# VectorE's second reading of a bank, two steps later in its order

### What is the reference?

```python
x = x + self_attention(layernorm(x), Wq_down, Wk_down, Wv_down, Wq_up_c, ..., Wc)
x = x + cross_attention(layernorm(x), ctx, ctx, mask, w_q, b_q, w_k, b_k, w_v, b_v, w_o, b_o)
x = x + experts(layernorm(x), router_w, router_b, w1, b1, w2, b2)

# in both attentions, for each of 16 heads
scores = einsum('bhqd,bhkd->bhqk', q, k) * scale
att = softmax(where(mask, scores, -inf))
y = einsum('bhqk,bhkd->bhqd', att, v)
```

### Which lines change?

Each step whose bank ScalarE reads before VectorE gets a second entry, `rest`, two places later (at the same place for `xt` of the first two turns). VectorE does its part of the step at `rest` and passes over the step itself; TensorE and ScalarE do their parts where they did. `FREED`, which turns "this step's bank is free" into a count of VectorE's semaphore, is numbered in VectorE's new order. No arithmetic is changed.

```diff
--- before.py
+++ after.py
@@ -64,6 +64,11 @@
 def by_scalar(s):
 
     return s[0] == "xt3" or (s[0] in ("qk", "v") and is_cross(s[1]) and (s[0] == "v" or s[2] == 0))
+
+
+def second_reader(s):
+
+    return high_first(s) and not by_scalar(s)
 
 
 def program():
@@ -128,6 +133,10 @@
     put(base + 2 * SPAN + 39, "bo")
     put(base + SPAN + 1, "key", 0)
     put(base + 2 * SPAN + 1, "key", 1)
+    for u in list(at):
+        for s in at[u]:
+            if s[0] in M_KINDS and second_reader(s):
+                put(u + (0 if s[0] == "xt" and s[1] < 2 else 2), "rest", *s)
 
     return [s for u in sorted(at) for s in sorted(at[u], key=lambda s: ORDER.get(s[0], len(ORDER)))]
 
@@ -145,7 +154,9 @@
 M = ordinals(STEPS, lambda s: s[0] in M_KINDS)
 BY_M = sorted(M, key=M.get)
 HI = ordinals(STEPS, high_first)
-FREED = ordinals(STEPS, lambda s: s[0] in M_KINDS and not by_scalar(s))
+
+FREED = ordinals([s[1:] if s[0] == "rest" else s for s in STEPS if not (s[0] in M_KINDS and second_reader(s))],
+                 lambda s: s[0] in M_KINDS and not by_scalar(s))
 PO = ordinals(STEPS, pooled)
 
 
@@ -895,7 +906,10 @@
                             nc.vector.tensor_tensor_reduce(out=bank, in0=bank, in1=tri[:, S - keys:S], scale=1.0, scalar=-3.0e38,
                                                            op0=ALU.add, op1=ALU.max,
                                                            accum_out=mx[:, g % 2, at:at + 1]).then_inc(max_done, 1)
-                    if kind not in M_KINDS or by_scalar(s):
+                    if kind == "rest":
+                        s = s[1:]
+                        kind = s[0]
+                    elif kind not in M_KINDS or high_first(s):
                         continue
                     bank = m_bank(s)
                     dve.wait_ge(m_ready, M[s] + 1)
@@ -988,9 +1002,9 @@
                 last.then_inc(prep_lo, 1)
 
             first = STEPS.index(("ln", 0)) + 1
-            second = STEPS.index(("xt", 0, 1)) + 1
+            second = STEPS.index(("rest", "xt", 0, 1)) + 1
             third = STEPS.index(("qk", 0, 1, 1)) + 1
-            fourth = STEPS.index(("xt", 1, 1)) + 1
+            fourth = STEPS.index(("rest", "xt", 1, 1)) + 1
             nc.vector.memset(ones, 1.0)
             run(STEPS[:first])
```

### What did one profiled run look like?

How to read it: one execution, slowest core, us unless ns; L and a number is a source line. 1 busy time by engine, 2 the same in 40 slices (tenths; PEclk the granted TensorE clock), 3 DMA queues, 4 the chain that set the end, 5 groups by cost and what they waited for, 6 DMA issues and landing times. The chain is left out here.

```text
span 1293.7 us, 21922 instructions
## 1 busy us (share of the span) xinstructions
PE 1144.6 (88%) x7616; PEld 683.2 (53%) x7616; DVE 969.7 (75%) x2633; ACT 713.2 (55%) x1429; POOL 530.1 (41%) x728
## 2 busy tenths in 40 slices
PE   5699999999999999999999999999996218999994
PEld 2454545555455554544445454545333217888984
DVE  6678788788888778888888887878861577666551
ACT  6035555545555556676767676666773104565561
POOL 4656375654758443434242424240212003454332
PEclk9669899899999999999999999999999558999997
DMA  5551533515335243342525252415110504454322
GB/s 169 114 116 33 117 85 80 115 35 131 84 99 126 91 115 98 102 100 81 116 66 116 66 115 67 99 54 112 34 42 25 185 4 164 111 112 119 98 26 25
DMA packets 89330, 117.94 MB, mean 91 GB/s; under 512 B 12065, under 2 KB 59105, under 8 KB 89090
## 3 DMA queue, kind: packets, MB, share of 16 engines
q1 hardware_dynamic: 83074, 107.97, 32.5%
q0 software_dynamic: 6144, 8.52, 4.0%
HBM read 48.63 MB, written 16.91 MB: 51 GB/s over the span
## 5 line engine op out<-in xcount | busy, mean ns | idle before, releaser
L785 ACT ACTIVATE probs<-ps_st 128x512 f32<-128x512 f32 (+3 forms) x1024 | 476.5, 518 | 269.6 <-PE ps_st L618 265.6
L638 PE MATMUL ps_p<-kst,qst 63*128 63x512 f32 (+3 forms) x1024 | 383.5, 436 | 9.7 <-DVE mx L895 8.0
L618 PE MATMUL ps_st<-qst,kst 64*128 64x512 f32 (+3 forms) x1024 | 360.1, 419 | 9.2 <-ACT probs L785 8.4
L893 DVE TENSOR_REDUCE mx<-ps_p 128x1 f32<-128x512 f32 x512 | 322.3, 681 | 43.0 <-PE ps_p L638 42.2
L618 PEld LDWEIGHTS ps_st<-qst,kst 64*128 64x128 f32 x1024 | 165.9, 187 | 261.7 <-ACT probs L785 199.9
L895 DVE CUSTOM_DVE_ANT_0 ps_p<-ps_p,tri 128x128 f32<-128x128 f32 (+3 forms) x512 | 238.1, 515 | 13.7 <-PE ps_p L638 12.6
L599 PE MATMUL ps_o<-probs,vals 128*32 128x512 f32 (+3 forms) x2048 | 234.4, 530 | 14.6 <-POOL probs L508 14.6
L638 PEld LDWEIGHTS ps_p<-kst,qst 63*128 63x128 f32 x1024 | 172.5, 189 | 35.3 <-DVE mx L895 15.8
L450 POOL TENSOR_SCALAR lnw<-mv 128x4 f32<-128x4 f32 x24 | 5.1, 211 | 337.1 <-DVE mv L879 337.0
L508 POOL TENSOR_SCALAR_AFFINE_SELECT probs<-probs 128x512 f32<-128x512 f32 x128 | 79.2, 635 | 85.9 <-ACT probs L785 85.5
L1278 PE MATMUL moe_ps_y<-moe_w,moe_hid_h 128*128 128x256 f32 x512 | 94.6, 283 | 0.0
(11 more groups left out here) (224 smaller groups left out, 1893.5 us busy)
## 6 DMA issues: line engine op xcount, KB each, us to landing
qst<-qk_h SPq DMA_DIRECT2D x64, 256.0 KB, 4.7
kst<-qk_h SPq DMA_DIRECT2D x64, 256.0 KB, 4.9
qst<-qk_l SPq DMA_DIRECT2D x32, 256.0 KB, 5.4
kst<-qk_l SPq DMA_DIRECT2D x32, 256.0 KB, 4.9
moe_w1r<-in_w_dram SPq DMA_DIRECT2D x8, 1024.0 KB, 5.0
moe_w2r<-in_w_dram SPq DMA_DIRECT2D x8, 1024.0 KB, 9.9
xin<-in_x_dram SPq DMA_DIRECT2D x8, 512.0 KB, 4.1
xres<-in_x_dram SPq DMA_DIRECT2D x8, 512.0 KB, 3.9
```

The costliest lines, as they stand in the source:

```text
L618: last = nc.tensor.matmul(out, kst[rows, t % 2, pair, kt * P:(kt + 1) * P], qst[rows, t % 2, pair, lo:S], start=True, stop=not masked)
L638: last = nc.tensor.matmul(ps_p1[:, i % 3, 0:keys], qst[rows, t % 2, pair, qt * P:(qt + 1) * P], kst[rows, t % 2, pair, 0:keys], start=True ...
L785: nc.scalar.activation(probs[:, kt, j, 0:n], ps_st[:, i % 2, 0:n], ACT.Exp, scale=float(DH) ** -0.5).then_inc(exp_done, 1)
L893: nc.vector.tensor_reduce(mx[:, g % 2, at:at + 1], bank, AX.X, ALU.max).then_inc(max_done, 1)
```

### How fast was the old version?

| What | Before |
|---|---|
| median of 3 runs | 1292.88 us |
| the profiled execution | 1295.45 us |
| its span | 1293.7 us |
| mean granted TensorE clock | 0.939 |
| TensorE busy | 1144.6 us (88%) |
| VectorE busy | 969.7 us (75%) |
| ScalarE busy | 713.2 us (55%) |
| GpSimd busy | 530.1 us (41%) |
| TensorE busy from 60 to 480 us (self attention) | 395.93 of 420 us |
| TensorE busy from 480 to 950 us (cross attention) | 460.11 of 470 us |

### Faster or slower?

The kernel now needs 1.3% less time.

| What | Before | After |
|---|---|---|
| median of 4 runs | 1291.07 us (1288.27 to 1294.58) | 1276.01 us (1270.53 to 1279.03) |
| ratio to before | | 0.9869, 95% interval 0.9846 to 0.9893 |
| the profiled execution, its span | 1295.45 us, 1293.7 us | 1277.17 us, 1275.4 us |
| mean granted TensorE clock of that execution | 0.939 | 0.936 |
| TensorE busy | 1144.6 us | 1129.0 us |

The change made the kernel faster by 1.3%. Two executions of the last kernel under "The experiments" were over 1.5% longer than its fastest and are left out of the comparisons. All engines did the same work before and after; TensorE's busy time fell by 15.6 us. The scores for the maxima alone fell from 383.5 to 369.5 us with the same 1024 instructions and no higher granted clock, so time in which a matmul stands still counts in part as busy.

A forecast was written before the change was run, and what follows sets the result against it. TensorE's own order was taken to bound the kernel between 60 and 950 us, VectorE only in spots. 1293 us less 13 us of maxima bank waits plus 3 us of new waits gave 1283 us, range 1273 to 1293 us.

The forecast's parts named there:

- What bounds the kernel: Between 60 and 950 us TensorE's own order bounds, ScalarE's exponentials come next, VectorE only in spots; bank waits cost 25.3 us.
- The main cause: At 80 second-reader steps VectorE idles 47.8 us for ScalarE's copy, then subtracts, with finished maxima scores behind it.
- The step that failed: TensorE's maxima bank waits: 80% of 25.3 us vanish, about 20 us, of which two thirds, 13 us, shorten the kernel.
- The discount of a third: Only two thirds of the removed maxima bank waits counted, 13 us, as some lie beside waits for an exponential.
- The new waits: Three of five kinds of moved step have their bank retaken four steps later: about 0.1 us for some 40, 3 us.
- the first term: Gain from fewer TensorE waits for maxima banks between 60 and 950 us, put at 13 us.
- the second: Cost of new waits where banks of moved steps are taken again, put at 3 us.
- The strongest way to the other side: Late projection banks hold TensorE 0.4 us at 40 retakings (16 us), only 8 us regained: about 1301 us; chance of slower 0.08.

The follow-up runs named there:

- the last kernel under "The experiments": The changed kernel with only the 32 xt steps moved, ot and cross keys left in place: 1277.83 and 1294.77 us in the two runs used, no ratio on record.

### Why was the prediction right in its direction and too small in its size?

**What bounds the kernel: right.** I had said that TensorE's own order bounds the attention stages and VectorE only in spots, where all three banks of maxima scores are full. VectorE did the same work before and after (969.7 and 970.4 us), and the gain came from TensorE being held up less.

**The main cause: VectorE's wait for ScalarE's copy together with its subtraction, standing in front of finished maxima scores for longer than the three maxima banks cover.** Taking away the wait alone, with 0.74 to 0.75 us of other work left at its place (and the low terms left out), gave the whole gain: 1275.8 us, 0.9870 of the kernel before (0.9842 to 0.9899), where the change gave 0.9869. In the traces of before and after the idle time for the copies was 47.8 us and went to nothing, and TensorE's waits for a maxima bank fell from 25.3 to 10.8 us.

**Either part alone nearly fits.** With the wait back in place and only the subtraction moved, the kernel took 1286.7 us, 5.3 us below the 1292.0 us of the kernel before by the medians, and 10.8 of 18.7 us when the times are taken to an equal granted clock. The two shares add up to more than the whole, so they overlap: TensorE is held up by what the sum of wait and work exceeds a slack. The quarters of a turn bear that out. In the self attention quarter with both `xt` steps, 0.46 us of wait and 0.69 us of work a step (as in the stretch shown) lengthened the quarter from 14.06 to 15.07 us, while the wait alone made it 14.24 us and other work of 0.74 us alone 14.25 us. In cross attention the wait alone left the quarter with the second key step at 14.89 us (before 14.71, after 14.38), but 0.50 us of that is a bank of the keys that came free late, for which TensorE's router transposes stood; 0.23 us at most is left for the wait of 1.23 us. An estimate from these is a slack of 0.65 to 1.0 us: 1.15 us a step less half of the 1.01 us, and 1.23 us less 0.23 us. I had named both, wait and subtraction, but not that either alone would nearly fit.

**The step that failed: how much of the bank waits shortens the kernel.** I had taken 80% of 25.3 us as removed and counted only two thirds of that, 13 us, since some waits lie beside waits for an exponential. Removed were 14.5 us, less than the 20 I had put, but the kernel gained 15 us by the medians and 16.9 us by the ratio, more than the listed waits fell; with the 1.1 us that the new waits cost, this term measured 16 to 18 us. The discount of a third was wrong. A listed wait understates the delay: in the stretch shown, 0.59 us of the weight queue's wait stood for 0.72 us from transpose to projection (2.98 against 2.26 us). Nor do the listed sums of that queue add up to the time, since its waits for an exponential rose meanwhile from 185.5 to 200.8 us. What makes up the rest of the difference is open.

**The new waits: right that they come, put too high.** I had put 3 us against the change for projection banks that come free later. The trace lists 4.1 us of them. With the second reading one place later they are 0.8 us, and one quarter of cross attention is 14.16 us long in place of 14.38 us, in five turns: they cost 1.1 us, all of it at the bank of the keys. The run times do not resolve that (1273.9 against 1274.3 us at equal clock).

**The sum.** 13 - 3 = 10 us was forecast, 1283 us; measured were 1276.0 us, inside the range. With 16 to 18 us for the first term and 1.1 us for the second the forecast would have been right to 2 us. I had said that the stages before 60 us and after 950 us hardly change. In the two traces the start was 1.3 us shorter and the end 1.6 us longer, small and nearly cancelling.

**The strongest way to the other side did not happen.** Projection banks would have had to hold TensorE 0.4 us at some 40 places, 16 us; the longest such wait of those listed is 0.4 us and their sum is 4.1 us. The mechanism exists: where the wait stayed in place and the subtraction came two places later, the keys' bank held TensorE 0.50 us a turn.

### What carries over to other kernels?

Where an in-order engine reads a bank as the second reader, put its part behind one piece of work that is already finished in its input: one place was enough here, and two brought nothing more but held one bank too long, 0.22 us in each of five turns. Read the queue behind a wait, not the wait: 20.7 us of idling at 16 key steps brought 4.3 us, and 9.5 us at 32 `xt` steps about 9 us, since loss begins only where wait and work together exceed what the buffers cover. Where kernels' times differ by half a per cent, compare stretches at the same granted clock before naming a cause.

### What did the runs show of the hardware?

- A subtraction on VectorE with both operands in SBUF took up to 2.29 us instead of 0.69 us while GpSimd ran a 2.37 us operation, and ended 0.55 us after it; with one operand in PSUM, or as a maximum over one SBUF operand, it took 0.69 and 0.73 to 0.755 us. The Trainium skill, page SBUF — State Buffer, section SBUF: two separate sides, says that a VectorE operation with two SBUF inputs and a GpSimd operation that reads SBUF take a shared pair of ports as an exclusive lock for a whole instruction, and that the one that comes second blocks. The trace agrees in both directions: in the same kernel GpSimd's mask operation, started at 251.19 us within such a subtraction (250.94 us, 0.69 us), took 0.93 us where the median is 0.635 us.
- Runs differed by 7.6 us for each 0.01 of mean granted clock. In the traces the clock was 1.00 (2.4 GHz) through nearly all of the attention stages from 110 us on and fell to 0.50 (1.2 GHz) in single stretches: from 133 to 140, 242 to 249 and 481 to 485 us in the kernel before, and from 234 to 241, 340 to 347, 394 to 398 and 886 to 890 us after. TensorE was busy throughout each of these. A second quarter of a self attention turn with such a stretch of 7 us took 15.6 us where the same quarter at full clock took 13.2 us. So a mean over six turns that holds such a stretch can hide a difference of a few tenths. What makes the clock fall there was not tried.
